# Down projection of a fused attention and ternary FFN layer: plain tiles against one level of Strassen on pairs of tiles

### What is the reference?

```python
x = layernorm(x + attention(x, w_qkv, w_out))      # 16 heads of 64, rotary, causal
def act_quant(x):    # per token, 8 bit
    s = 127 / clip(max|x|, 1e-5);    return clip(round(x * s), -128, 127) / s
def weight_quant(w): # ternary, one scale
    s = 1 / clip(mean|w|, 1e-5);     return clip(round(w * s), -1, 1) / s
bitlinear(x, w) = act_quant(x) @ weight_quant(w).T
h = silu(bitlinear(x, w_gate)) * bitlinear(x, w_up)   # 1024 -> 4096
x = layernorm(x + bitlinear(h, w_down))               # 4096 -> 1024
```

### What was edited?

Two tiles of 128 tokens form a pair. With the four quarters of the pair's h (two tiles by two halves of the inner dimension) and the four quarters of the down weight, the 2x2 block product is done in seven products after Strassen instead of eight: each product is 16 matmuls of 128x128 by 128x512, and is added to one or two quarters of the output, with either sign. VectorE makes the sums of quarters of h (`mix`, in place or into three more operands), takes the offset off (`to_int`), and adds each product into the residual in SBUF (`read`). GpSimd makes the five sums of weight quarters from what `dunit` gives; the seven weight operands are stored to DRAM, and loaded again for every pair as 1 MB each, in 2 KB pieces, into three buffers, then seven at the end. The lag is 8 tiles instead of 4: four pairs are multiplied among tiles 8 to 15 (a product behind every second chunk), four pairs after them. Of those, pairs 4 and 5 go together, weight by weight. Pair 6 and pair 7 follow with the weights that are already there; the loads of four late weights are issued one for every two products. In the residual's reading and in the transposes the order of issue changes too.

```diff
...
+    d_td = nc.dram_tensor("tds", [7, 4, 128, 2048], FP8, kind="Internal").ap()
...
-        TD = at("TD", o_V, [128, 32, 1024], FP8)
...
+        TS = [at("TS", o + i * 8 * K, [128, 16, 512], FP8) for o, n in ((o_V, 3), (o_ring, 4)) for i in range(n)]
+        tdst = [at("tdst", o_V + i * 9 * K, [128, 9 * 1024], FP8) for i in range(2)]
...
+        AQ = [[at("AQ", o + i * 4 * K, [128, 16, 128], F16) for i in range(n)]
+              for o, n in ((o_E, 5), (o_xT, 7), (o_wqk, 4))]
+        for a, o, n in ((0, o_tail + 16 * K, 2), (2, o_tail, 3)):
+            AQ[a] += [at("AQ", o + i * 4 * K, [128, 16, 128], F16) for i in range(n)]
...
-        LAGD = 4
+        LAGD = 8
+        NPAIR = NT // 2
+        SET_OF = (0, 0, 0, 0, 0, 2, 1, 0)
+        BEFORE = {1: 0, 2: 1, 3: 2, 4: 3, 7: 4}
+        YR_OF = (0, 1, 0, 1, 0, 2, 3, 4)
+        DUNIT = [3 * x for x in range(16)]
+        SLOT_OF = (2, 3, 1, 0, 5, 6, 4)
+        A_OF = (0, 3, 4, 5, 1, 2, 6)
+        A_NEED = (1, 2, 5, 6, 7, 9, 8)
+        GOES = (((0, 1, 1), (1, 1, 1)), ((0, 0, 1), (1, 0, 1)), ((0, 0, 1), (1, 1, 1)), ((0, 0, -1), (0, 1, 1)),
+                ((0, 0, 1),), ((1, 0, 1), (1, 1, -1)), ((1, 1, 1),))
+        S_BANKS = (AV[0], AV[1], SU)
+        PROD = [(p, k) for p in range(4) for k in range(7)]
+        PROD += [(p, k) for k in range(7) for p in (4, 5)] + [(p, k) for p in (6, 7) for k in range(7)]
...
+        FINISH = [0, 1, 2, 3, 4, 5, 6, 7, 8, 10, 9, 11, 12, 13, 14, 15]
...
+        def t_slot(p, k):
+            y = 7 * min(p, 4) + k
+            return (y % 3, y // 3 + 1) if y < 31 else (y - 28, 1)
+        def prods_after(t, n):
+            p = (t - LAGD) // 2
+            if t < LAGD or n % 2 == 0:
+                return []
+            if t % 2 == 0:
+                return [(p, n // 2)]
+            return [(p, 4 + n // 2)] if n < 7 else []
...
-            def down(t, dst, last):
-                order = [(kc, hf) for kc in range(32) for hf in range(2)]
-                if last:
-                    order = [(kc, hf) for hf in range(2) for kc in range(32)]
-                for kc, hf in order:
-                    if kc == 0:
-                        if t == 0:
-                            sy.wait_ge(s_ao, 32)
-                        elif t < NT - LAGD:
-                            sy.wait_ge(s_ev, 2 * (t - 1) + hf + 1)
-                        elif t == NT - LAGD:
-                            sy.wait_ge(s_sg, 8 * NT)
-                        else:
-                            sy.wait_ge(s_ev, 2 * (t - 2) + hf + 1)
-                    if kc % 8 == 0:
-                        sy.wait_ge(s_hT, 4 * t + kc // 8 + 1)
-                    if kc % 2 == 0:
-                        sy.wait_ge(s_td, kc // 2 + 1)
-                    ins = e.matmul(dst[hf], hqT[:, kc, :], TD[:, kc, hf * 512:(hf + 1) * 512],
-                                   start=(kc == 0), stop=(kc == 31))
-                    if kc % 8 == 7 and hf == 1:
-                        ins.then_inc(s_dn, 1)
-                    elif kc == 31:
-                        ins.then_inc(s_dh, 1)
-            for t in range(NT + LAGD):
-                td = t - LAGD
-                if t < NT:
-                    if t + 2 < NT:
-                        outproj(t + 2, 0, range(8))
-                    for n in range(8):
-                        gate_up(t, n)
-                        if n == 1 and t + 2 < NT:
-                            outproj(t + 2, 1, range(8))
-                    if td >= 0:
-                        down(td, AV, False)
+            def product(p, k):
+                y = prod_no[p, k]
+                ts, n = t_slot(p, k)
+                sy.wait_ge(s_A[p % 2], 9 * (p // 2) + A_NEED[k])
+                sy.wait_ge(s_ts_in[ts], 16 * n)
+                if y < 2:
+                    sy.wait_ge(s_ao, 32)
+                elif y == 2:
+                    sy.wait_ge(s_ln, 32)
                 else:
-                    down(td, AV if (t - NT) % 2 else G, td == NT - 1)
+                    sy.wait_ge(s_wa, reads_upto[y - 3])
+                for kc in range(16):
+                    ins = e.matmul(S_BANKS[y % 3], AQ[SET_OF[p]][A_OF[k]][:, kc, :], TS[ts][:, kc, :],
+                                   start=(kc == 0), stop=(kc == 15))
+                ins.then_inc(s_prod, 1)
+            for t in range(NT):
+                if t + 2 < NT:
+                    outproj(t + 2, 0, range(8))
+                for n in range(8):
+                    gate_up(t, n)
+                    if n == 1 and t + 2 < NT:
+                        outproj(t + 2, 1, range(8))
+                    for p, k in prods_after(t, n):
+                        product(p, k)
+            for p, k in PROD[28:]:
+                product(p, k)
...
-            def dunit(i, first):
-                k = i % 2
+            def dunit(x, first):
+                k, i, late = x % 2, x // 2, x % 2
                 if first:
-                    if i >= 2:
-                        sy.wait_ge(s_td, i - 1)
+                    if x >= 2:
+                        sy.wait_ge(s_td, x - 1)
                     on(e.tensor_scalar(dcmp[k], dstg[k], wsc[:, 8:9], F8_STEP, ALU.mult, ALU.min, saturate=False),
-                       s_ds[k], 16 * (i // 2 + 1)).then_inc(s_dc, 1)
+                       s_ds[k], 16 * (x // 2 + 1)).then_inc(s_dc, 1)
                 else:
                     sy.wait_ge(s_at, NSTEP)
-                    on(e.tensor_scalar(TD[:, 2 * i:2 * i + 2, :].rearrange("p a b -> p (a b)"), dcmp[k],
+                    if i >= 2:
+                        sy.wait_ge(s_tdst[i % 2], 16 * (i // 2))
+                        sy.wait_ge(s_comb, 5 * (i - 1))
+                    out = tdst[i % 2].rearrange("p (s k c) -> p k s c", s=9, k=2)
+                    out = out[:, :, 0:2, :] if late else out[:, :, 7:9, :]
+                    on(e.tensor_scalar(out, dcmp[k].rearrange("p (k s c) -> p k s c", k=2, s=2),
                                        -F8_STEP, 1.0 / F8_STEP, ALU.max, ALU.mult, saturate=False),
-                       s_dc, i + 1).then_inc(s_td, 1)
+                       s_dc, x + 1).then_inc(s_td, 1)
...
-            def hconv(t, g):
-                if t:
-                    sy.wait_ge(s_dn, 4 * (t - 1) + g + 1)
-                on(e.tensor_scalar(hqT[:, g * 8:(g + 1) * 8, :].rearrange("p a b -> p (a b)"),
-                                   hraw[:, g * 8:(g + 1) * 8, :].rearrange("p a b -> p (a b)"), -RND16, None,
-                                   ALU.add), s_hr[g], 16 * (t + 1)).then_inc(s_hT, 1)
...
-            def evac(t, src):
-                sy.wait_ge(s_yr[t % 2], 16 * (t // 2 + 1))
-                if t:
-                    sy.wait_ge(s_ot, 32 * t)
...
+            def to_int(p, i):
+                A = flat(AQ[SET_OF[p]][i])
+                on(e.tensor_scalar(A, A, -RND16, None, ALU.add), s_hr[i + 4 * SET_OF[p]],
+                   32 * (1 if SET_OF[p] else min(p, 5) + 1)).then_inc(s_A[p % 2], 1)
+            def mix(p, k):
+                a, b, c, d, x5, x6, x7 = [flat(A) for A in AQ[SET_OF[p]]]
+                if k in (2, 3, 6) and p in BEFORE:
+                    sy.wait_ge(s_prod, prod_no[BEFORE[p], k] + 1)
+                n = 9 * (p // 2)
+                if k == 2:
+                    ins = on(e.tensor_tensor(x5, a, d, ALU.add), s_A[p % 2], n + 2)
+                elif k == 3:
+                    ins = on(e.tensor_tensor(x6, a, b, ALU.add), s_A[p % 2], n + 3)
+                elif k == 4:
+                    ins = on(e.tensor_tensor(b, b, d, ALU.subtract), s_A[p % 2], n + 6)
+                elif k == 6:
+                    ins = on(e.tensor_tensor(x7, c, a, ALU.subtract), s_A[p % 2], n + 4)
+                else:
+                    ins = on(e.tensor_tensor(c, c, d, ALU.add), s_A[p % 2], n + 8)
+                ins.then_inc(s_A[p % 2], 1)
+            def read(p, k):
+                n = prod_no[p, k]
+                for tok, hf, sign in GOES[k]:
+                    t = 2 * p + tok
+                    y = half(yr[YR_OF[p]][tok], hf)
+                    sy.wait_ge(s_yr[YR_OF[p]], 32 * (1 if p > 4 else p // 2 + 1))
+                    sy.wait_ge(s_wa, read_before[p, k, tok, hf])
+                    on(e.scalar_tensor_tensor(y, S_BANKS[n % 3], (dsc if sign > 0 else ndsc)[:, t:t + 1], y,
+                                              ALU.mult, ALU.add), s_prod, n + 1).then_inc(s_wa, 1)
+                for i, (tok, hf, sign) in enumerate(GOES[k]):
+                    if not any((tok, hf) == g[:2] for m in range(k + 1, 7) for g in GOES[m]):
+                        t = 2 * p + tok
+                        link(on(e.bn_stats(cols2(t, 6 * hf, 6), half(yr[YR_OF[p]][tok], hf)),
+                                s_wa, reads_upto[n] - len(GOES[k]) + i + 1))
...
+                    if t >= LAGD and t % 2 == 0:
+                        m = n
+                        if m == 1:
+                            to_int(p, 1)
+                            to_int(p, 2)
```

(292 more changed lines are left out.)

89 lines of the change are left out of this document (31 added, 58 removed).

### What does the profiler show before the change?

One profiled execution on the slowest core, in us unless ns is written; L12 is line 12 of the kernel. 1 busy time (PEld: TensorE's weight loads), 2 busy tenths in 40 slices (PEclk: granted clock), 3 DMA queues, 4 the chain that ended last, 5 costly groups with the idle time before them and its releaser, 6 DMA issues.

```text
span 1193.9 us, 22460 instructions; the slowest of 8 cores (1184.5 to 1193.9 us)
## 1 busy us (share of the span) xinstructions
PE 1120.0 (94%) x8838; PEld 515.5 (43%) x8838; DVE 705.4 (59%) x999; ACT 602.0 (50%) x815; POOL 114.4 (10%) x186
## 2 busy tenths in 40 slices
PE   3997889899889878999999999999999999999998
PEld 1443444444444433444444444444444444444443
DVE  2368787677778644788864554554554554543443
ACT  3337678788888887244443433433433433432300
POOL 3011223122331230000000000000000000000000
PEclk9999999999999998999999999999999999999999
DMA  9999999976999984677783443444443433332472
GB/s 281 311 332 329 280 298 325 305 252 192 331 317 334 301 276 135 208 216 215 196 191 100 115 104 100 115 104 100 112 106 100 110 82 98 82 89 71 115 155 75
DMA packets 152983, 225.56 MB, mean 189 GB/s; under 512 B 108144, under 2 KB 112368, under 8 KB 137520
## 3 DMA queue, kind: packets, MB, share of 16 engines
q1 hardware_dynamic: 149040, 214.28, 60.8%
q0 software_dynamic: 3840, 9.84, 3.0%
HBM read 148.19 MB, written 46.53 MB: 163 GB/s over the span
## 4 chain that ended last, share of the span: by engine, by line
PE 76%; DMA 9%; ACT 8%; DVE 2%; issue 2%; POOL 2%; SPq 0%; POOLq 0%; DVEq 0%
PE sc L780 37%; PE av L802 16%; PE pj L611 6%; ACT E L881 6%; PE pj L729 5%; PE av L704 4%; PE sc L657 4%; PE sc L802 2%; DMA ring<-wqk 2%; DMA ring<-wg 2%; DMA ring<-wv 2%; PE su L704 2%; DMA ring<-wu 1%; POOL E L1237 1%; DVE part L993 1%
## 5 line engine op out<-in xcount | busy, mean ns | idle before, releaser
L881 ACT ACTIVATE E<-sc 128x1024 bf16<-128x1024 f32 (+1 forms) x288 | 263.5, 980 | 46.0 <-PE sc L657 45.7
L904 ACT ACTIVATE sg<-sc,st 128x512 bf16<-128x512 f32 x128 | 87.8, 686 | 332.1 <-PE sc L780 331.9
L780 PE MATMUL sc<-TU,xqT 128*128 128x512 fp8e4 x1024 | 241.9, 379 | 0.0
L780 PE MATMUL sc<-TG,xqT 128*128 128x512 fp8e4 x1024 | 241.9, 379 | 0.0
L802 PE MATMUL av<-TD,hqT 128*128 128x512 fp8e4 x896 | 195.7, 379 | 0.0
L1126 DVE TENSOR_TENSOR h<-sc,sg 128x512 f32<-128x512 f32 x128 | 88.3, 690 | 162.0 <-PE sc L780 153.2
L780 PEld LDWEIGHTS sc<-TU,xqT 128*128 128x128 bf16 x1024 | 100.2, 98 | 120.8
L780 PEld LDWEIGHTS sc<-TG,xqT 128*128 128x128 bf16 x1024 | 100.2, 98 | 120.8
L611 PE MATMUL pj<-xT,wqk 128*64 128x512 bf16 (+1 forms) x928 | 131.9, 395 | 19.7 <-DVE xT L969 18.1
L802 PEld LDWEIGHTS av<-TD,hqT 128*128 128x128 bf16 x896 | 87.7, 98 | 105.7
L657 PE MATMUL sc<-QK,QK 64*128 64x512 bf16 (+3 forms) x640 | 96.7, 356 | 25.6 <-ACT E L881 18.2
(11 more groups left out here) (88 smaller groups left out, 867.1 us busy)
## 6 DMA issues: line engine op xcount, KB each, us to landing
ring<-wg SPq DMA_DIRECT2D x28, 1024.0 KB, 16.6
ring<-wu SPq DMA_DIRECT2D x28, 1024.0 KB, 10.9
ring<-wd SPq DMA_DIRECT2D x16, 1024.0 KB, 10.6
dstg<-wd SPq DMA_DIRECT2D x16, 1024.0 KB, 6.9
hqs<-hq SPq DMA_DIRECT2D x64, 256.0 KB, 3.1
ring<-wqk SPq DMA_DIRECT2D x8, 1024.0 KB, 12.9
ring<-xu SPq DMA_DIRECT2D x8, 1024.0 KB, 24.8
swp<-QK POOLq DMA_DIRECT2D x64, 128.0 KB, 8.2
```

Source lines behind the costliest of these rows:

```text
L780: ins = e.matmul(bank[n % 2], xqT[t % 2][:, kc, :], W[:, n, kc * 512:(kc + 1) * 512], start=(kc == 0), stop=(kc == 7))
L881: on(e.activation(E[s % NE][:, :, a:z], SC[s % 2][:, :, a:z], AF.Exp, bias=-CSTAB, scale=0.125), s_sc, s + 1).then_inc(s_exp, 1)
L904: on(e.activation(sg[n % 2], G[n % 2], AF.Silu, scale=col(t, 19)), s_g, i + 1).then_inc(s_sg, 1)
```

### What were the times without the change?

| quantity | value |
| --- | --- |
| time, median of 3 runs | 1196.03 us (1192.88 to 1200.0) |
| profiled execution: its own time | 1195.53 us |
| its span, slowest core (of 1184.5 to 1193.9) | 1193.9 us |
| TensorE busy | 1120.0 us, 94% |
| VectorE busy | 705.4 us, 59% |
| ScalarE busy | 602.0 us, 50% |
| GpSimd busy | 114.4 us, 10% |
| granted TensorE clock, mean of a core | 0.988 to 0.993 |
| DMA | 225.56 MB, mean 189 GB/s |

### Faster or slower?

New time over old: 0.9951, so close to no change.

The changed kernel takes 1193.32 us (median of 19 runs; the kernel before took 1198.36 us in 19 runs beside them). The ratio is 0.9951, with a 95% interval of 0.9928 to 0.9974: faster by half a per cent, where two per cent were forecast. The ratios here leave out executions in which the cores of a die ran at a lowered clock (4 of these 19), so they are not quite the quotient of the two medians. In the profiled execution the cores differ much more than before: their spans go from 1166.1 to 1187.4 us (before: 1184.5 to 1193.9), and the slowest sets the time.

The account below looks back on a forecast made before the run. TensorE was taken as the bound, busy all the time where the change acts. 1196 - 27.5 us of matmuls + 3 to 4 us of end waits = 1172, plus 1 us for middle waits: 1173 us, range 1166 to 1188.

Parts of the forecast that it names:

- 1 us of waits in the middle: Allowance added for waits in the middle of the kernel: 1 us more, taking the sum from 1172 to 1173 us.
- The 128 matmuls saved, 27.5 us: Down projection: 896 matmuls in place of 1024; 128 fewer at 0.215 us save 27.5 us, all on TensorE's path.
- The weights leave room in DMA: Tiles 8 to 15: weight loads add 7 MB per 86 us, 85 GB/s on top of 101, which leaves room.
- The end bound by VectorE, 3 to 4 us: After the last gate and up: TensorE's 96.2 us against VectorE's 93 us; TensorE waits 3 to 4 us, mostly pairs 4 and 5.
- The rival forecast: Each of 56 products waits half a microsecond or more for weights, operand or bank: 28 us back, 1202 us; slower 0.06.

### Why was the prediction right in its sum and wrong in the time?

The forecast was 1173 us with a range of 1166 to 1188, from 1196; the measured time was 1193.32 beside 1198.36 for the kernel before, a ratio of 0.9951. Its sum was 27.5 us saved in matmuls, 3 to 4 us of waits at the end, 1 us of waits in the middle.

**The main cause.** When the last tile's gate and up are done, 28 of the 56 down products are left; this place is called the seam here. Shortly before it the loads of the weight operands (1 MB for each product) and the transposing loads of h for two pairs of tiles, 4 and 5, meet in DMA. The last operands of pair 4 land late, VectorE halts in program order at their conversion, frees no PSUM bank, and TensorE waits 4.6 to 21.3 us, 15.8 in the mean of the eight cores. With the last 13 of the 35 weight loads nearly left out (0.6 MB read in place of 13) and nothing else changed, all cores waited 2.4 us and the ratio was 0.9796; with 4.5 MB of the 13 read it was 0.9802. The difference, 0.0155 of 1198 us, is an estimate of what the traffic of the weights at the seam took back: 18.6 us. The forecast's ratio was 0.981 (1173 of 1196), missed by 0.014, or 17 us; without that traffic the sum comes out within 2 us.

**The 128 matmuls saved, 27.5 us: right.** A core's stretch from the first gate matmul to the last matmul was 709.4 us before (up to 710.8). It was 684.4 us where the late weights did not disturb: 25.0 less, which is 27.5 but for the 2.4 us wait that was left.

**"The weights leave room in DMA": the step that failed.** The forecast worked it out as an average, 85 GB/s on top of 101 in the tiles, and put no wait for DMA at the seam. In the tiles it was right: DMA moved 185 GB/s on the slowest core between 900 and 1000 us (share 0.73, from 0.39) and TensorE did not wait. But the schedule brings the transposes of pair 4 and of pair 5, sixteen of 256 KB, within about one and a half tiles, where a pair of tiles has eight elsewhere. From 1040 to 1080 us the slowest core moved 222 GB/s at a share of 1.15, and operands were late; without the late weights core 7 moved 178 GB/s at 0.98, and none was. The forecast had looked at how much is moved per pair, and not at when. Neither figure is a limit that was found: with 4.5 MB of the 13 read the share reached 1.14 on a core that waited only the 2.4 us, and with the second four of pair 5's transposes issued about 20 us earlier six cores moved 239 to 258 GB/s in the same stretch and waited no longer either.

**What each DMA waits behind: not asked.** SyncE issues in order, and a transpose that takes 1.2 us to issue when DMA is free took up to 12 us here: the last four of pair 4 took 10.1 to 26.5 us over the cores with all the weights, and 9.4 to 10.9 us without the late ones. What is behind them in the queue slips too. Order alone was not it: with pair 5's last four transposes put behind pair 4's the ratio was 0.9968 (0.9939 to 0.9997). Nor was it the transposing of pair 5's loads: with plain loads of the same bytes it was 0.9939. Nor the number of pieces of the weight loads: with 8 KB pieces in place of 2 KB it was 0.9991.

**The end bound by VectorE, 3 to 4 us: the size about right.** The forecast took it from rows of VectorE, and these held (reads 0.743 us, sums 1.20 to 1.22, conversions 0.685 where 0.84 was taken). Without the late weights TensorE waits 2.4 us once, for the conversion of pair 4's first operand, which stands behind the last chunk of h in VectorE's order, and not again to the end, with VectorE 34.4 to 35.7 of 40 us busy between 1080 and 1120 us. So it is one wait at the start of the end, not a little in each product.

**The rival forecast had the right resources and the wrong form.** It spoke of half a microsecond at each of 56 products, for weights, operand or bank, and 1202 us. Apart from the 2.4 us it was one wait at one bank on seven of eight cores, up to 18.9 us long, since VectorE has one program order for the conversions and for the reads that free banks.

**The metric is the slowest core.** In the profiled execution the fastest core took 1166.1 us, the slowest 1187.4; before, the cores lay 9 us apart. Over 15 executions of the changed kernel the mean of all cores is 1178.7 us and the mean of the slowest 1190.7 us, and seven different cores were the slowest at one time or another. With the second four of pair 5's transposes issued about 20 us earlier the mean of all cores was 1177.0 us and the ratio stayed at 0.9953. The forecast gave one number for a core and did not ask what the slowest of eight would be when each can fall behind.

**What stays open.** Why on one core four transposes take 10 us to issue and on another 20 or 30, with the same program, was not tried: it may be the other cores' traffic, or where each stands in its own queue. The late loads were cut on all eight cores at once, so whether the crowding lies in a core's own DMA engines or in memory that cores share is not shown; nor is which of the 13 loads matter, nor what rate DMA could have kept up there. That 2 KB pieces are better than 8 KB is likely (mean wait 15.8 against 21.5 us in one execution each) and not shown by the time, whose intervals overlap (0.9951 and 0.9991).

### What carries over to other kernels?

When a change saves matmuls and pays in DMA traffic, add up the traffic for the stretch where the schedule changes phase and not only for the steady part; ask there which transfer is issued last, what stands ahead of it in the same in-order queue, and which in-order engine will halt on it. The cost need not be in proportion: here leaving out two thirds of the late weight bytes took nearly the whole wait away. And with eight cores a mean wait is not the price, the longest is.

### What was not expected of the hardware?

- Issuing a transposing DMA from SyncE costs SyncE time, and more of it in the crowded kernel: at least 1.2 us, 1.24 us in the median before, 1.96 us in the median after and 11.9 us at most on the slowest core; from issue to landing 3.8 to 8.8 us before (median 4.1), 4.3 to 20.8 us after (median 7.4).
- The granted TensorE clock was 0.63 in the ten us in which it stood still, and 0.90 in the thirty after; 16 matmuls took 4.89 us right after the wait and 3.6 us at full clock: for a part of them the clock was still at 1.2 and not at 2.4 GHz.
- Even the wait of 2.4 us cost clock on some cores and not on others: in the two kernels with less late weight traffic the 16 matmuls behind it took 5.30 us on four cores of sixteen, and 3.61 us on the rest. That is why their stretch is 686.1 us and not 684.4.
- With plain loads of 256 KB in the place of eight transposing ones, the mean wait was 10.4 us and not 15.8 (one execution each), and the time stayed where it was.
